# A zero-tile warm-up for TensorE, idle turns taken out, and graph 2's score tiles in two banks, in a two-layer graph network on one core

## The chip, the cores and the metric

The kernel runs on one core of one Trainium2 chip. The metric is the device time of one execution in microseconds (us), as the median of several runs. TensorE (PE) multiplies, VectorE (DVE), ScalarE (ACT) and GpSimd (POOL) do elementwise work, and SyncE (SP) issues most of the transfers. PE's matmuls write to eight PSUM banks of 128 x 512 float32.

## The reference, cut to what matters

32 graphs of 256 nodes with 256 features go through two layers, all in float32:

```python
# layer 0: masked attention
Q, K, V = x @ Wq, x @ Wk, x @ Wv
sc = where(adj == 0, -inf, Q @ K.T * scale)       # all-masked rows: 0
y  = x + (softmax(sc) @ V) @ Wo + bo
x  = layer_norm(y, gamma0, beta0)
# layer 1: neighbour means in two directions
for j in (1, 2):
    m = (adj == j);  part_j = (m / (sum(m) + 1e-13)) @ x
out = relu(concat(part_1, part_2) @ W + b) + x
out = layer_norm(out, gamma1, beta1)
```

## The kernel before, in words

Nothing is tiled across cores; the graphs go through one after another, as a software pipeline written out by hand. Each engine has its own instruction list, and semaphores tie the lists together; the order of the work is the order in which each list is written.

**Weights first.** Wq (issued by SP) and Wk, Wv, Wo (issued by ACT) arrive by DMA. PE turns Wq and Wk by transposing matmuls against an identity tile `ident` (`turn_weight`, L401), DVE and ACT copy the turned halves out (L1114, L793), and `query_weights` (L419) forms Wq Wk^T, so that scores need one product fewer per graph. ACT and DVE split it into a high and a low part (L797, L911). Wv and Wo are joined in the same way (L401, L1121, L409). A float32 matmul stands in the trace as two instruction pairs (a weight load and a matmul each); a transposing one as one pair.

**Idle turns.** Ahead of the weights PE waits for `ident`, which POOL makes (L1256, L1258), and then calls `keep_busy(14)` (L394): 14 transposes of `ident` into a bank nobody reads. A second call, `keep_busy(4)`, stands behind `turn_prob(0, 0)`.

**One graph's attention.** PE: `query` (L460 to L465), `scores` (L384 to L388; two tiles of 128 rows, t = 0 and 1, into the two halves of one PSUM bank, with one semaphore `s_made` raised after both), `values` (same lines). DVE: `score` (L940) adds the mask, takes the row minimum and raises `scored` once per tile. ACT: `exponentials` (L709) turns the scores into probabilities, tile by tile. PE: `turn_prob` (L516) transposes them for graphs 0 to 3 (later graphs go through a DMA instead). ACT and DVE split values and probabilities (L716, L721, L911), and PE does `attention` (L384 to L388). DVE adds the residual (L978), POOL and ACT do the layer norm (L1271 to L1280, L678, L665), POOL scales (L1293, L1297), and ACT and POOL split the result (L737, L1304). Layer 1 follows: PE `neighbours` (L441) against the float masks of ACT (`float_mask`, L688), then `z_tiles`.

**Order around the change.** The first four graphs are written out call by call; from graph 5 a loop takes over, in which each step mixes the stages of five graphs. In the written-out part PE does `scores(0, 2)`, `values(0, 2)`, `turn_prob(0, 2)`, `query(0, 3)`, `attention(0, 2)`. ACT does, for the same stretch, `norm(0, 0, 0, t)`, `x_hi(0, 3)`, `float_mask(0, 0, 0)`, `exponentials(0, 2)`, `value_hi(0, 2)`, `prob_hi(0, 2)`, `h_high(0, 0)`. DVE does `attention_residual(0, 1, 1)`, `score(0, 2, 0)`, `score(0, 2, 1)`. SP's list has its own waits: it turns graph 1's mask by DMA (L289) when DVE has made it, and loads the next blocks of x (L259) behind that.

The functions that the change and the prediction touch:

Of the kernel before, what the change touches and what calls it, by code (L numbers as in the profile page):

```python
# [13 lines left out]
P = 128  # L14
# [5 lines left out]
def gnn_kernel(nc: bass.Bass, x, adj, Wq, Wk, Wv, Wo, bo, gamma0, beta0, W1, b1, gamma1, beta1, out):  # L20
    G, N, D = x.shape
# [11 lines left out]
    with ExitStack() as ctx:  # L33
        def sb(name, shape, dt=F32):
            return ctx.enter_context(nc.sbuf_tensor(name, shape, dt))

        def sem(name):
            return ctx.enter_context(nc.semaphore(name))
# [2 lines left out]
            return sb(name + "_hi", shape, F32R), sb(name + "_lo", shape, F32R)  # L41

        ident = sb("ident", [P, P])
        minus_half, eps_c = (sb(n, [P, T]) for n in ("minus_half", "eps_c"))
        edge_c = sb("edge_c", [P, 1])
        wq_s, wk_s, wv_s, wo_s = (sb(n, [P, C, D]) for n in ("wq_s", "wk_s", "wv_s", "wo_s"))
# [21 lines left out]
        neg_score = sb("neg_score", [P, T, N])  # L68
# [26 lines left out]
        BQ, BV, BS, BZ0, BZ1, BN0, BN1, BO0 = bank  # L95
# [12 lines left out]
        def q_bank(g):  # L108
            return BO0 if g == 0 else BQ

        def s_bank(g):
            return BN1 if g == 1 else BS

        def o_bank(g, t):
            return BZ0 if (g, t) == (1, 0) else BZ1 if g in (0, 1) and t == 1 else (o_end if g == LAST else o_ps)[t]
# [7 lines left out]
        def x_pair(g):  # L123
            return first_part(0) if g in (1, 3, HEAD + 1) else (xT_hi, xT_lo)
# [36 lines left out]
        def folded(g):  # L161
            return HEAD <= g < TAIL
# [7 lines left out]
        def natural(a, g):  # L170
            return a.rearrange("p (k j q) -> p j k q", k=C, q=Q) if folded(g) else a
# [10 lines left out]

        p_out, p_folded = sem("p_out"), sem("p_folded")
        p_in = [sem("p_in0"), sem("p_in1")]
        zeros_set, ident_set, const_set = sem("zeros_set"), sem("ident_set"), sem("const_set")
        wT_made, wqT_out, wkT_out, wvT_out, w_made, w_hi_set, w_ready = (
            sem(n) for n in ("wT_made", "wqT_out", "wkT_out", "wvT_out", "w_made", "w_hi_set", "w_ready"))

        xT_made, q_made, v_made, s_made, z_made, pT_made, o_made, nb_made = (
            sem(n) for n in ("xT_made", "q_made", "v_made", "s_made", "z_made",  # L190
                             "pT_made", "o_made", "nb_made"))

        q_hi_set, v_hi_set, xT_hi_set, pT_hi_set, nb_hi_set, h_hi_set = (
            sem(n) for n in ("q_hi_set", "v_hi_set", "xT_hi_set", "pT_hi_set", "nb_hi_set", "h_hi_set"))
# [4 lines left out]
        mask_n_set, no_edge_set, q_lo_set, v_lo_set, xT_lo_set, pT_lo_set, nb_lo_set = (  # L199
            sem(n) for n in ("mask_n_set", "no_edge_set", "q_lo_set", "v_lo_set",  # L200
                             "xT_lo_set", "pT_lo_set", "nb_lo_set"))
# [16 lines left out]
        def wait(eng, s, value):  # L218

            if not isinstance(value, int) or value > 0:  # L220
                eng.wait_ge(s, value)
# [23 lines left out]
        def turn_count(p, c):  # L245

            return 16 * p + 32 * (c // 2 + 1)
# [132 lines left out]
        def _(pe):  # L380
            def product(dst, terms, lo_set, count):

                for n, ((a_hi, _), (b_hi, b_lo)) in enumerate(terms):
                    pe.matmul(dst, a_hi, b_lo, start=(n == 0), stop=False)  # L384
                    pe.matmul(dst, a_hi, b_hi, start=False, stop=False)  # L385
                wait(pe, lo_set, count)
                for n, ((_, a_lo), (b_hi, _)) in enumerate(terms):
                    mm = pe.matmul(dst, a_lo, b_hi, start=False, stop=(n == len(terms) - 1))  # L388
                return mm

            def keep_busy(count):

                for _ in range(count):
                    pe.transpose(BO0[:, 0:P], ident[:, :], ident[:, :])  # L394

            def turn_weight(w, ps, halves):

                for e in halves:
                    for n in range(C):
                        turned_w = ps[:, e * D:(e + 1) * D].rearrange("p (k j q) -> p j k q", k=C, q=Q)  # L400
                        mm = pe.transpose(turned_w[:, n * C:(n + 1) * C, :, :],  # L401
                                          w[:, n, e * P:(e + 1) * P], ident[:, :])
                mm.then_inc(wT_made, 1)
# [9 lines left out]
            def query_weights(parts):  # L413

                for e in range(C):
                    pe.wait_ge(wqT_out, e + 1)
                    pe.wait_ge(wkT_out, e + 1)
                    for k in range(C):
                        mm = pe.matmul(parts[k], wqT[:, e, k * P:(k + 1) * P], wkT[:, e, :],  # L419
                                       start=(e == 0), stop=(e == C - 1))  # L420
                        if e == C - 1:
                            mm.then_inc(w_made, 1)
# [64 lines left out]
            def scores(p, c):  # L487

                x_hi, x_lo = x_pair(c)
                wait(pe, q_hi_set, p + c + 1)  # L490
                for t in range(T):
                    rows = slice(t * P, (t + 1) * P)
                    dst = s_bank(c)[:, t * N:(t + 1) * N]
                    mm = product(dst.rearrange("p (j k q) -> p j k q", k=C, q=Q) if folded(c) else dst,
                                 [((qT_hi[:, d, rows], qT_lo[:, d, rows]),
                                   (natural(x_hi[:, d, :], c), natural(x_lo[:, d, :], c))) for d in range(C)],
                                 q_lo_set, p + c + 1)
                mm.then_inc(s_made, 1)

            def values(p, c):  # L500
# [10 lines left out]
            def turn_prob(p, c):  # L511

                wait(pe, prob_set, T * (p + c + 1))
                for t in range(T):
                    for m in range(T):
                        mm = pe.transpose(BS[:, m * N + t * P:m * N + (t + 1) * P],  # L516
                                          prob[:, t, m * P:(m + 1) * P], ident[:, :])
                mm.then_inc(pT_made, 1)
# [32 lines left out]
            def neighbours(p, g):  # L551

                wait(pe, masks_set, J * (p + g + 1))
                for d in range(C):
                    nb_chunk(p, g, d)
# [16 lines left out]
            def step(p, c):  # L572
# [3 lines left out]
                query(p, c + 1)  # L576
                neighbours(p, c - 2)

            pe.wait_ge(ident_set, 1)
            keep_busy(14)  # L580
            for w_in, w, parts in ((wq_in, wq_s, wq_ps), (wk_in, wk_s, wk_ps)):
                pe.wait_ge(w_in, 16)
                for e in range(C):
                    turn_weight(w, parts[e], (e,))
            query_weights((BZ0[:, 0:D], BV[:, 0:D]))
            pe.wait_ge(vo_in, 32)
            turn_weight(wv_s, wv_ps, range(C))
# [5 lines left out]
            pe.wait_ge(w_ready, C + 1)  # L593
            values(0, 0)
            turn_prob(0, 0)
            keep_busy(4)
            scores(0, 1)
            pe.wait_ge(v_lo_set, 1)
            values(0, 1)
# [49 lines left out]
        def _(act):  # L649
# [8 lines left out]
            def flat(a):  # L658
                return a[:, :, :].rearrange("p c n -> p (c n)")
# [24 lines left out]
            def float_mask(p, c, j):  # L684

                wait(act, turned[c % 2], turn_count(p, c))
                wait(act, nb_made, C * (p + c - 1))
                act.activation(maskT[:, c % 2, :, j, :], mask_t[:, c % 2, j, :, :], ACT.Copy)\  # L688
                   .then_inc(masks_set, 1)
# [13 lines left out]
            def exponentials(p, c):  # L703

                if folded(c - 1):
                    wait(act, p_out, 16 * (p + c) - 16 * HEAD)
                for t in range(T):
                    wait(act, scored, T * (p + c) + t + 1)
                    act.activation(prob[:, t, :], neg_score[:, t, :], ACT.Exp, scale=-1.0,  # L709
                                   bias=neg_max[:, t:t + 1],  # L710
                                   accum_out=prob_sum[:, c % 2, t:t + 1]).then_inc(prob_set, 1)
# [11 lines left out]
            def x_hi(p, c):  # L723

                wait(act, xT_made, p + c + 1)
                act.activation(flat(x_pair(c)[0]), x_bank(c)[:, :], ACT.Copy).then_inc(xT_hi_set, 1)
# [93 lines left out]
                norm(0, 0, 0, t)  # L820
            act.wait_ge(v_made, 2)
            x_hi(0, 3)
            float_mask(0, 0, 0)
            exponentials(0, 2)
            value_hi(0, 2)
            prob_hi(0, 2)
            h_high(0, 0)
# [78 lines left out]
        def _(dve):  # L906
# [26 lines left out]

            def score(p, c, t):

                if t == 0:
                    dve.wait_ge(const_set, 3)
                    wait(dve, s_made, p + c + 1)
                    wait(dve, no_edge_set, p + c + 1)
                dve.tensor_tensor_reduce(out=neg_score[:, t, :], in0=s_bank(c)[:, t * N:(t + 1) * N],  # L940
                                         in1=no_edge[:, c % 2, t, :], scale=SCALE, scalar=3.0e38,
                                         op0=ALU.add, op1=ALU.min,
                                         accum_out=neg_max[:, t:t + 1]).then_inc(scored, 1)
# [142 lines left out]
            def step(p, c):  # L1086
# [22 lines left out]
                mask(p, c, 1, 1)  # L1109
                degrees(p, c - 1)  # L1110

            for e in range(C):
                dve.wait_ge(wT_made, e + 1)
                dve.tensor_scalar(wqT[:, e, :], wq_ps[e][:, e * D:(e + 1) * D], -1.0, None, ALU.mult)\  # L1114
                   .then_inc(wqT_out, 1)
# [289 lines left out]
```

## Time and profile before

| | |
|---|---|
| median of 3 runs | 359.5 us (359.4 to 359.66) |
| the profiled execution, own time | 360.12 us |
| its span, first to last instruction | 358.3 us |
| PE / DVE / ACT / POOL busy | 97% / 93% / 92% / 86% of the span |

How to read it: the span is what the profiler sees between the first and the last instruction; 1.82 us of the profiled execution's own time lie outside it. Times in the rows count from the span's start. "Idle before" is the time that an engine stood still ahead of a group, with what ended it. PE's matmuls are pipelined: the end of one is modelled and overlaps the start of the next, so the distance from start to start (here called the pitch) says what one costs in a stream, and the listed duration does not. PEld is PE's weight load, which overlaps its matmuls.

### The profile page before, as it was taken

What the parts mean: (1) busy time and instruction counts of PE and PEld (TensorE: products, weight loads), DVE (VectorE), ACT (ScalarE), POOL (GpSimd) and SP (SyncE); (2) the same over time, 40 slices, a digit from 0 to 9 for tenths busy, and PEclk for the clock granted to TensorE, in tenths of its full rate; (3) what the DMA queues carried; (4) which work ended last, traced back from release to release, by engine and by line L of the source; (5) the groups of instructions that cost most, each with busy time, mean ns of one, the idle gap of its engine ahead of it and who ended that gap; (6) DMA issues with size and microseconds to landing.
All of it is one profiled execution on the core that took longest, in us unless ns stands there. A gap on an engine that the chain in (4) does not pass through costs nothing.

```text
span 358.3 us, 10078 instructions
## 1 busy us (share of the span) xinstructions
PE 347.5 (97%) x2626; PEld 332.1 (93%) x2626; DVE 333.8 (93%) x1101; ACT 330.1 (92%) x840; POOL 307.1 (86%) x387
## 2 busy tenths in 40 slices
PE   8999999999999999999999999999999999999991
PEld 6998999999999999999999999999999999999881
DVE  2898789999999999999999999999999999999897
ACT  3678899999999999999999999999999999999963
POOL 0267588999999999999999999999999999999976
PEclk9999999999999999999999999999999999999998
DMA  7849556886767666666766767676666667663203
GB/s 206 235 118 164 103 161 165 162 192 175 191 176 188 160 176 178 179 178 178 187 166 176 179 175 186 164 189 169 179 173 175 178 178 181 179 172 90 61 0 118
DMA packets 134983, 58.75 MB, mean 164 GB/s; under 512 B 101168, under 2 KB 134960, under 8 KB 134960
## 3 DMA queue, kind: packets, MB, share of 16 engines
q1 hardware_dynamic: 133312, 57.31, 62.9%
q10 hardware_dynamic: 1648, 1.18, 1.1%
q8 instruction: 9, 0.15, 0.2%
q14 instruction: 14, 0.11, 0.2%
HBM read 34.60 MB, written 15.47 MB: 140 GB/s over the span
## 4 chain that ended last, share of the span: by engine, by line
PE 79%; POOL 7%; ACT 5%; DMA 3%; issue 2%; DVE 2%; SPq 0%; POOLq 0%; DVEq 0%; ACTq 0%
PE bank L388 17%; PE bank L385 17%; PE bank L384 17%; PE bank L441 14%; PE bank L461 4%; PE bank L465 4%; PE bank L460 4%; POOL y L1288 1%; POOL rstd L1274 1%; ACT y L665 1%; DMA wq_s<-in_L_gnn_Wq_dram 1%; POOL y L1324 1%; DMA prob_blocks<-prob_scratch 1%; ACT square L678 1%; ACT prob L709 1%
## 5 line engine op out<-in xcount | busy, mean ns | idle before, releaser
L665 ACT ACTIVATE y<-y,affine 128x256 f32<-128x256 f32 x122 | 66.3, 594 | 3.1 <-POOL affine L1280 3.1
L385 PE MATMUL bank<-w_hi,nb_hi 128*128 128x256 f32 x248 | 64.3, 282 | 0.0
L384 PE MATMUL bank<-w_lo,nb_hi 128*128 128x256 f32 x248 | 64.1, 281 | 0.0
L678 ACT ACTIVATE square<-y,ln_sum 128x256 f32<-128x256 f32 x122 | 61.4, 504 | 2.1 <-DVE y L966 0.6
L1317 POOL TENSOR_TENSOR x_bo<-x_s,bo_r 128x512 f32<-128x512 f32 x32 | 41.5, 1297 | 13.2 <-DMA bo_r<-in_L_gnn_bo_dram 10.1
L925 DVE TENSOR_SCALAR_CACHE_REDUCE mask_n<-adj_s 128x256 bf16<-128x256 int32 x128 | 51.2, 407 | 0.3
L388 PE MATMUL bank<-w_hi,nb_lo 128*128 128x256 f32 x248 | 49.9, 283 | 0.3 <-DVE nb_lo L911 0.2
L1274 POOL TENSOR_TENSOR rstd<-var_eps,minus_half 128x2 f32<-128x2 f32 x64 | 44.5, 696 | 5.0
L385 PEld LDWEIGHTS bank<-w_hi,nb_hi 128*128 128x128 f32 x248 | 46.7, 188 | 0.0
L384 PEld LDWEIGHTS bank<-w_lo,nb_hi 128*128 128x128 f32 x248 | 46.7, 188 | 0.0
L1304 POOL TENSOR_TENSOR h_lo<-h,h_hi 128x512 fp32r<-128x512 f32 x31 | 40.2, 1297 | 5.1 <-ACT h_hi L737 4.7
L1324 POOL TENSOR_TENSOR y<-y,gamma_r 128x512 f32<-128x512 f32 x30 | 38.9, 1296 | 6.0 <-ACT y L665 4.7
L1297 POOL TENSOR_TENSOR h<-y,beta_r 128x512 f32<-128x512 f32 x31 | 40.1, 1292 | 3.6 <-POOL y L1293 1.7
L1293 POOL TENSOR_TENSOR y<-y,gamma_r 128x512 f32<-128x512 f32 x31 | 40.3, 1298 | 2.6 <-ACT y L665 2.4
L911 DVE TENSOR_TENSOR nb_lo<-bank,nb_hi 128x512 fp32r<-128x512 f32 x62 | 41.8, 680 | 0.0
L688 ACT ACTIVATE maskT<-mask_t 128x512 fp32r<-128x512 bf16 x64 | 39.6, 622 | 0.1
L1288 POOL TENSOR_TENSOR y<-y,beta_r 128x512 f32<-128x512 f32 x30 | 38.9, 1298 | 0.1
L388 PEld LDWEIGHTS bank<-w_hi,nb_lo 128*128 128x128 f32 x248 | 38.2, 188 | 0.7 <-DVE nb_lo L911 0.7
L441 PE MATMUL bank<-maskT,h_hi 128*128 128x512 f32 x120 | 37.9, 397 | 0.0
L441 PE MATMUL bank<-maskT,h_lo 128*128 128x512 f32 x120 | 37.8, 396 | 0.0
L731 ACT ACTIVATE nb_hi<-bank 128x512 fp32r<-128x512 f32 x62 | 35.6, 583 | 0.4 <-PE bank L545 0.4
L709 ACT ACTIVATE prob<-neg_score,neg_max 128x256 f32<-128x256 f32 x64 | 32.0, 507 | 1.2 <-DVE neg_max L940 1.1
(160 smaller groups left out, 1236.8 us busy)
## 6 DMA issues: line engine op xcount, KB each, us to landing
adj_s<-in_adj_dram SPq DMA_DIRECT2D x32, 256.0 KB, 2.9
x_s<-in_x_dram SPq DMA_DIRECT2D x32, 256.0 KB, 2.8
x_blocks<-in_x_dram SPq DMA_DIRECT2D x126, 64.0 KB, 2.5
out_dram<-y SPq DMA_DIRECT2D x31, 256.0 KB, 2.2
prob_scratch<-prob SPq DMA_DIRECT2D x27, 256.0 KB, 2.2
prob_blocks<-prob_scratch SPq DMA_DIRECT2D x108, 64.0 KB, 2.3
mask_t<-mask_n SPq DMA_TRANSPOSE x64, 2.8
w_s<-in_L_gnn_W_dram SPq DMA_DIRECT2D x1, 512.0 KB, 4.6
```

Of the source, the lines that this page charges most:

```text
L384: pe.matmul(dst, a_hi, b_lo, start=(n == 0), stop=False)
L385: pe.matmul(dst, a_hi, b_hi, start=False, stop=False)
L388: mm = pe.matmul(dst, a_lo, b_hi, start=False, stop=(n == len(terms) - 1))
L441: mm = pe.matmul(nb_ps[d][:, :], part[:, m, d * P:(d + 1) * P], maskT[:, c % 2, m, :, :].rearrange("p j n -> p (j n)"), start=(n == 0 and ...
L665: act.activation(y, y, ACT.Identity, bias=affine[:, g % 2, layer, 0, t:t + 1], scale=affine[:, g % 2, layer, 1, t:t + 1]).then_inc(norm_se ...
L678: act.activation(square[:, T * layer + t, :], ends(layer, g)[t][:, 0:D] if g >= late(layer) else y[:, t, :], ACT.Square, scale=-float(D), ...
L911: return dve.tensor_tensor(lo, full, hi.bitcast(F32), ALU.subtract)
L925: dve.tensor_scalar(mask_n[:, c % 2, t, j, :], adj_s[:, c % 2, t, :], float(j + 1), DEGREE_EPS, ALU.is_equal, ALU.add, accum_out=degree[:, ...
L1274: pool.tensor_tensor(rstd[:, root(layer, g), :], var_eps[:, root(layer, g), :], minus_half[:, :], ALU.pow)\
L1288: pool.tensor_tensor(y, y, over_tiles(beta1_r), ALU.add).then_inc(out_set, 1)
L1317: pool.tensor_tensor(x_bo[:, g % 2, :, :], x_s[:, g % 2, :, :], over_tiles(bo_r), ALU.add)\
L1324: pool.tensor_tensor(y, y, over_tiles(gamma1_r), ALU.mult).then_inc(scaled1, 1)
```

## The change

It makes a zero tile `blank` as DVE's first instruction, and lets PE begin with 17 float32 matmuls of it, each with 128 x 128 weights and 64 moving columns, in place of the 14 transposes of `ident`. PE waits for `ident` behind them. Three transposes of `ident` are put between the turning of Wk and `query_weights`. The four idle turns behind `turn_prob(0, 0)` are dropped. Graph 2's second score tile goes to bank BN1 instead of the second half of BS, a semaphore `s_first` tells when the first tile is made, and DVE's `score` of graph 2 waits tile by tile. On ACT, `exponentials(0, 2)` moves ahead of `float_mask(0, 0, 0)`.

```diff
+        blank = sb("blank", [P, P])
...
-        def s_bank(g):
-            return BN1 if g == 1 else BS
+        def s_bank(g, t=0):
+            return BN1 if g == 1 or (g, t) == (2, 1) else BS
...
+            def warm_up(count):
+
+                for _ in range(count):
+                    pe.matmul(BO0[:, 0:P // 2], blank[:, :], blank[:, 0:P // 2], start=True, stop=True)
...
-                    dst = s_bank(c)[:, t * N:(t + 1) * N]
+                    dst = s_bank(c, t)[:, t * N:(t + 1) * N]
...
+                    if c == 2 and t == 0:
+                        mm.then_inc(s_first, 1)
                 mm.then_inc(s_made, 1)
...
+            pe.wait_ge(blank_set, 1)
+            warm_up(17)
             pe.wait_ge(ident_set, 1)
-            keep_busy(14)
             for w_in, w, parts in ((wq_in, wq_s, wq_ps), (wk_in, wk_s, wk_ps)):
                 pe.wait_ge(w_in, 16)
                 for e in range(C):
                     turn_weight(w, parts[e], (e,))
+            keep_busy(3)
             query_weights((BZ0[:, 0:D], BV[:, 0:D]))
...
             turn_prob(0, 0)
-            keep_busy(4)
             scores(0, 1)
...
             x_hi(0, 3)
+            exponentials(0, 2)
             float_mask(0, 0, 0)
-            exponentials(0, 2)
             value_hi(0, 2)
...
             def score(p, c, t):
 
-                if t == 0:
+                if c == 2:
+                    dve.wait_ge((s_first, s_made)[t], (1, c + 1)[t])
+                    dve.wait_ge(no_edge_set, c + 1)
+                elif t == 0:
                     dve.wait_ge(const_set, 3)
                     wait(dve, s_made, p + c + 1)
                     wait(dve, no_edge_set, p + c + 1)
-                dve.tensor_tensor_reduce(out=neg_score[:, t, :], in0=s_bank(c)[:, t * N:(t + 1) * N],
+                dve.tensor_tensor_reduce(out=neg_score[:, t, :], in0=s_bank(c, t)[:, t * N:(t + 1) * N],
...
+            dve.memset(blank[:, :], 0.0).then_inc(blank_set, 1)
             for e in range(C):
                 dve.wait_ge(wT_made, e + 1)
```

## Rows read from the trace of the kernel before

**Rows 1.** Busy time by stretch, all engines: stretch, length, PE, PEld, DVE, ACT, POOL, clock

```profile
50.00:330.00 280.00, 280.00 (x2155) 270.01 (x2153) 273.17 (x916) 274.82 (x700) 261.11 (x322) 1.00 0.68 176
```

**Rows 2.** What PE waited for, longest first: total us, times, longest

```profile
PE bank L394 <- POOL ident L1258: 1.5, 1, 1.5
PE bank L516 <- ACT prob L709: 0.8, 1, 0.8
```

**Rows 3.** Timeline of PE, the first 12 us: start, us, instructions

```profile
1.52 3.25 PE L394 MATMUL bank<-ident 128*128 128x128 f32 x14 [1.52 <-POOL ident L1258]
4.88 1.12 PE L401 MATMUL bank<-ident,wq_s 128*128 128x128 f32 x4
5.79 1.06 PE L401 MATMUL bank<-ident,wk_s 128*128 128x128 f32 x4
6.99 2.16 PE L419 MATMUL bank<-wkT,wqT 128*128 128x256 f32 x8
8.99 0.60 PE L401 MATMUL bank<-ident,wv_s 128*128 128x128 f32 x4
```

**Rows 4.** Durations of single PE instructions, lines L401 and L419: min/median/max ns

```profile
L401 PE MATMUL bank<-ident,wk_s x4: 421/422/422, 5.8 to 6.4; 128*128 128x128 f32 x4
L401 PE MATMUL bank<-ident,wv_s x4: 273/273/273, 9.0 to 9.3; 128*128 128x128 f32 x4
L401 PEld LDWEIGHTS bank<-ident,wk_s x4: 231/231/231, 5.6 to 6.2; 128*128 128x128 f32 x4
L419 PEld LDWEIGHTS bank<-wkT,wqT x8: 190/190/330, 7.0 to 8.6; 128*128 128x128 f32 x8
```

**Rows 5.** Timeline of POOL and ACT, the first 10 us

```profile
0.73 0.20 POOL L1256 MEMSET ident<- 128x128 f32 x1 [0.29 <-POOLq L1394]
1.18 0.29 POOL L1258 TENSOR_SCALAR_AFFINE_SELECT ident<-ident 128x128 f32<-128x128 f32 x1 [0.25 <-POOL ident L1256]
6.46 0.81 ACT L793 ACTIVATE wkT<-bank 128x256 f32<-128x256 f32 x2 [1.86 <-PE bank L401]
```

**Rows 6.** DMA issues of the weights: KB each, us from issue to landing (wq and wk issued at 0.73)

```profile
wk_s<-in_L_gnn_Wk_dram ACTq DMA_DIRECT2D x1, 256.0 KB, 4.6
wq_s<-in_L_gnn_Wq_dram SPq DMA_DIRECT2D x1, 256.0 KB, 4.1
```

**Rows 7.** Timeline of PE, 17 to 29.4 us

```profile
17.57 0.60 PE L394 MATMUL bank<-ident 128*128 128x128 f32 x4
17.92 0.36 PE L384 MATMUL bank<-first_lo,qT_hi 128*128 128x256 f32 x1
...
26.04 0.40 PE L388 MATMUL bank<-xT_hi,qT_lo 128*128 128x256 f32 x2
...
26.75 0.40 PE L388 MATMUL bank<-xT_hi,qT_lo 128*128 128x256 f32 x2
...
28.17 0.40 PE L388 MATMUL bank<-wvo_hi,xT_lo 128*128 128x256 f32 x2
29.34 0.66 PE L516 MATMUL bank<-ident,prob 128*128 128x128 f32 x4 [0.77 <-ACT prob L709]
```

**Rows 8.** Timeline of ACT, 20 to 30.1 us

```profile
20.20 0.51 ACT L709 ACTIVATE prob<-neg_score,neg_max 128x256 f32<-128x256 f32 x1 [0.35 <-DVE neg_max L940]
...
27.55 0.61 ACT L688 ACTIVATE maskT<-mask_t 128x512 fp32r<-128x512 bf16 x1
28.19 0.51 ACT L709 ACTIVATE prob<-neg_score,neg_max 128x256 f32<-128x256 f32 x1
...
29.09 0.19 ACT L709 ACTIVATION_READ_ACCUMULATOR prob<-neg_score,neg_max 128x1 f32 x1
29.19 0.58 ACT L716 ACTIVATE v_hi<-bank 128x512 fp32r<-128x512 f32 x1
30.03 0.60 ACT L721 ACTIVATE pT_hi<-bank 128x512 fp32r<-128x512 f32 x1 [0.26 <-PE bank L516]
```

**Rows 9.** Timeline of DVE, 19 to 34 us

```profile
19.73 0.42 DVE L940 CUSTOM_DVE_ANT_0 neg_score<-bank,no_edge 128x256 f32<-128x256 f32 x1 [0.39 <-issue]
...
27.04 0.08 DVE L978 DVE_READ_ACCUMULATOR y<-bank,inv_sum,x_bo 128x1 f32 x1
27.72 0.42 DVE L940 CUSTOM_DVE_ANT_0 neg_score<-bank,no_edge 128x256 f32<-128x256 f32 x1 [0.60 <-issue]
...
33.02 0.73 DVE L1025 STREAM_TRANSPOSE bank<-x_blocks 128x512 f32<-128x512 f32 x1
```

**Rows 10.** Timeline of SP, 24 to 31 us

```profile
24.95 2.51 SPq L289 DMA_TRANSPOSE mask_t<-mask_n  x2
...
28.64 2.02 SPq L259 DMA_DIRECT2D x_blocks<-in_x_dram  x4
```

More of the change, by code:

```diff
@@ L184, in gnn_kernel @@
         p_in = [sem("p_in0"), sem("p_in1")]
-        zeros_set, ident_set, const_set = sem("zeros_set"), sem("ident_set"), sem("const_set")
+        blank_set, zeros_set, ident_set, const_set = (sem(n) for n in ("blank_set", "zeros_set", "ident_set", "const_set"))
         wT_made, wqT_out, wkT_out, wvT_out, w_made, w_hi_set, w_ready = (
@@ L191, in gnn_kernel @@
                              "pT_made", "o_made", "nb_made"))
+        s_first = sem("s_first")
         q_hi_set, v_hi_set, xT_hi_set, pT_hi_set, nb_hi_set, h_hi_set = (
```

## The prediction

> **What bounds the kernel now.** I read the busy times by stretch first. From 50 to 330 us PE is busy in all 280.00 us, DVE in 273.17 and ACT in 274.82 [rows 1]: PE sets the pace of the loop, and the others have 5 to 7 us to spare over these 280. So a microsecond by which PE comes earlier into the loop is a microsecond at the end, as long as the other engines come earlier too. The loop itself is not touched. All that can change lies in the first 50 us, and the list of PE's waits names its two largest: 1.5 us for the identity tile at the start, and 0.8 us for graph 2's probabilities [rows 2]. There is a loss that no wait shows: at the start PE runs at the lower of its two clock levels. The granted-clock column prints 1.00 there, but the same transposing matmul takes 422 ns at 5.8 us and 273 ns at 9.0 us [rows 4]. Eight L419 instructions take 2.00 us from 6.99 to 8.99 [rows 3], one at the low and seven at the high level, so the clock rose from 1.2 to 2.4 GHz at about 7.4 us, when PE had been at work since 1.52 us with two short breaks.
>
> All sums below are made against the profiled execution (360.12 us). It stands 0.62 above the median of the runs, 359.5, and I take the differences over to the median.
>
> **The idle turns behind graph 0's probabilities.** Four transposes start at 17.57, the next work at 17.92 [rows 7]; with a pitch of 0.11 they take 0.44 us. PE waits for nothing there, so all later PE work up to its next wait comes 0.44 earlier. The other engines follow by less: ahead of graph 1's scores DVE idled 0.39 and ahead of its exponentials ACT idled 0.35 [rows 8, 9], and no engine can come earlier by much more than its own idle time. I take 0.38 for DVE's and ACT's chain (residual, statistics, norm) up to graph 2.
>
> **Graph 2's scores and the moved exponentials.** Before: DVE is free at 27.12 and starts the score at 27.72, although both tiles were made at 27.15 by PE's record [rows 7, 9]; ACT does a float mask from 27.55 and the exponentials from 28.19 to 29.28 [rows 8]; PE starts to turn the probabilities at 29.34, after 0.77 us idle [rows 7]. After: the first tile is made at about 26.44 less 0.44, so s_first is no wait, and DVE starts when free, at 27.12 - 0.38 = 26.74. Its 0.42 end at 27.16. ACT comes to the exponentials where the mask stood, 27.55 - 0.38 = 27.17. Both are there together: the exponentials run from about 27.2 for 1.09 us to 28.3, and PE turns at 28.36 instead of 29.34, a gain of 0.98 us that contains the 0.44. Either part alone brings less: with the mask in front ACT is not free before 28.19 - 0.38 = 27.8, and if the old wait keeps its idle time, DVE's first tile is done at 27.72 - 0.38 + 0.42 = 27.8. The two other edits of this group cost nothing: bank BN1 is next written by the neighbours' matmuls after the turn, and the second wait of DVE is for a tile made at 26.71, while DVE is busy with the first until 27.08. The float mask now stands ahead of `value_hi` and `prob_hi`; `value_hi` starts near 28.7 instead of 29.19, and `prob_hi` waits for PE's turn in any case (30.03 before [rows 8], 29.2 after). The mask's own readers, the neighbours' matmuls and SP's third mask transpose, come over 2 us later.
>
> **What is late next.** SP starts graph 1's mask transpose at 24.95 as soon as DVE has made the mask, and graph 4's blocks of x behind it at 28.64 [rows 10]; that list comes only 0.38 earlier. The blocks are turned by DVE at 33.02 [rows 9]; their last part is issued near 30.2 and lands some 2.4 us later, at 32.6. With 0.38 off it lands at 32.2, where DVE would want it at 33.02 - 0.98 = 32.04. I take 0.15 off the gain: **0.83 us** for the middle. Its lower bound is 0.4, if DVE's unexplained 0.60 us of idle time [rows 9] stays in front of the score; its upper bound is 0.44 + 0.77 = 1.2, where PE's wait goes altogether.
>
> **The warm-up.** Its start: POOL's memset of the same size takes 0.20 us from 0.73 [rows 5]. DVE's should end near 0.93, and PE starts at 0.95 instead of 1.52. Its length is the unknown. 17 float32 matmuls are 34 weight loads and 34 matmuls. The weights land at 0.73 + 4.1 = 4.84 [rows 3, 6], so a pitch up to 3.89/34 = 0.114 us fits. The lower bound: the 128-column transpose has a pitch of 0.213 at the low clock (4 in 0.91 from 4.88 to 5.79, first one slower [rows 3]), and half the columns give 0.107, so 3.6 us, ending at 4.6. The upper bound: the weight load limits. A non-transposing load lasts 330 ns at the low clock against 231 for a transposing one [rows 4], and no row has a stream with so few columns behind each load; the pitch could be that of the transposes with their whole load, 0.213. I take the lower one, because every stream in the trace so far has had a pitch that follows its columns, but with little confidence. What the Trainium skill has in "TensorE: Matmul & The Clock Gate", section "LDWEIGHTS (loading the stationary operand)", the loaded columns over 1.2 GHz, would be an estimate of 107 ns for each load and would put the end at the same 4.6.
>
> **What the clock gives back.** If it is high when the weights land: Wq's transposes from 4.88 have a pitch of 0.11; Wk lands at 5.33 [rows 6], the second of its transposes ends at 5.80, and ACT copies from there instead of 6.46 [rows 5]. `query_weights` starts 0.53 after the copy's start, as before, at 6.33, and takes 1.83 instead of 2.00, ending at 8.16 against 8.99: 0.82 us. The three extra turns take 0.33 then and end at 6.2, hidden behind ACT's copy; at the low clock they take 0.64 and end at 7.29, 0.3 behind the old start of `query_weights`. If the clock rises only 0.57 us earlier, at 6.83, because PE starts that much earlier, the two nearly cancel and the start gives 0.1. Bounds: 0.82 gained, 0.1 lost. One trace cannot say when the clock rises in the next execution, and I take the middle, **0.4 us**.
>
> **Forecast.** 359.5 - 0.83 - 0.4 = 358.3 us. Chance 0.3.
>
> **Rival 1: the clock is high before the weights.** All 0.82 come: 359.5 - 0.83 - 0.82 = 357.85. For it: PE has work for 4 us ahead of the weights. Against it: with 3.0 us of transposes ahead of the weights the clock was still low at 6.4 [rows 3, 4]. Chance 0.15. The Trainium skill's section "Part 4: PE-mode transpose" of the same page says that transposes do not engage the full clock; by that rule the zero tile's real products would be what was missing, and this rival would be the likeliest. This trace speaks against the rule: the clock rose at about 7.4 us when PE had done 22 transposes and hardly one product.
>
> **Rival 2: the filler overruns a little.** With a pitch between the bounds, 0.16, the 34 pairs end near 3.96 + 17 x 0.16 = 6.7 (a clock that rises at 6.83 counted in), or near 5.8 with an early clock. From the filler's end to that of `query_weights` it takes 3.25 us at the high clock (5 x 0.11 + 0.32 to the copy, 0.53, 1.83). So it ends at 9.1 to 9.9, and the start loses 0.1 to 0.9, which gives the middle's gain back: 359.3 on the whole. Chance 0.22.
>
> **Rival 3, the other side: the weight loads set the warm-up's pitch.** At 0.213 the filler has done 27 pairs when the clock rises at 6.83, and the other 7 at 0.107 end it at 7.6. The turning of the weights, which have lain there since 4.84, starts 2.7 us late, and `query_weights` ends at 10.85, 1.86 late. 359.5 + 1.86 - 0.83 = 360.5. It decides from a pitch of 0.196 on, where the loss exceeds the gain by 0.72. For it speaks the longer load [rows 4]; against it, that loads have never been seen to limit. Chance 0.18.
>
> **Rival 4: the middle gives half.** DVE's 0.60 us of idle time with no releaser stays, or another transfer binds: 0.4 there and 0.2 at the start, 358.9. Chance 0.15.
>
> **Range and chances.** A measurement of this kernel can tell about 0.2% (0.72 us) from no change, so faster means under 358.8. The forecast nearly always, rival 1 always, and rivals 2 and 4 sometimes, come to 0.47; slower (over 360.2) is nearly all of rival 3 and a little of rival 2, 0.19; the rest is 0.34. The range from 357.6 to 360.3 leaves out the upper half of rival 3.
>
> **What would show it.** In the changed profile: the first PE instruction near 0.95; L401's first start at 4.88 (the filler fits) or later (rivals 2 and 3), and the pitch of the 34 pairs; the duration of L401's Wk transposes, 273 or 422 ns; the start of the L401 on Wv, 8.2 (rival 1), 8.6 (forecast), over 9.5 (rivals 2, 3). The distance from there to `turn_prob` of graph 2 was 20.35 us and should be 19.37; PE's wait ahead of it should be 0.3 instead of 0.77 by the record, and DVE's gap before graph 2's score should go. I am wrong if the gain is in neither place, or if PE has waits in the loop.

## The result: 1.1% slower

The changed kernel takes 363.44 us (median of 6 runs, 363.19 to 363.98), the kernel before 359.58 us beside it (6 runs). The ratio is 1.0114, with a 95% interval of 1.0100 to 1.0127. Forecast were 358.3 us and a range of 357.6 to 360.3; the measured time lies above its upper end. The profiled execution took 363.21 us, with a span of 361.4 against 358.3.

PE's timeline of the changed kernel, the first 14 us, in the columns of [rows 3]:

```profile
1.05 7.52 PE L396 MATMUL bank<-blank 128*128 128x64 f32 x34 [1.05 <-DVE blank L1125]
8.36 1.06 PE L408 MATMUL bank<-ident,wq_s 128*128 128x128 f32 x4
9.21 1.06 PE L408 MATMUL bank<-ident,wk_s 128*128 128x128 f32 x4
10.06 0.85 PE L401 MATMUL bank<-ident 128*128 128x128 f32 x3
10.71 2.54 PE L426 MATMUL bank<-wkT,wqT 128*128 128x256 f32 x8
13.08 0.60 PE L408 MATMUL bank<-ident,wv_s 128*128 128x128 f32 x4
```

The filler does not end with the weights' landing at 4.8 us but at 8.36: 34 pairs in 7.31 us are 0.215 us each, not 0.107 (the first takes 0.27, the others 0.213). And the clock is still low behind it. Durations of single PE instructions, as in [rows 4]:

```profile
L396 PEld LDWEIGHTS bank<-blank x34: 288/333/338, 1.0 to 8.0; 128*128 128x128 f32 x34
L396 PE MATMUL bank<-blank x34: 421/421/476, 1.0 to 8.1; 128*128 128x64 f32 x34
...
L408 PE MATMUL bank<-ident,wk_s x4: 421/421/421, 9.2 to 9.9; 128*128 128x128 f32 x4
...
L408 PE MATMUL bank<-ident,wv_s x4: 272/272/273, 13.1 to 13.4; 128*128 128x128 f32 x4
```

No filler pair and none of the turns of Wq and Wk ran at the high level, and of L426 only the last part did. The spacing of L426's instructions puts the rise from 1.2 to 2.4 GHz at 12.0 us, 11 us after PE began, against 7.4 before. Wv's transposes, with which the start ends, come at 13.08 instead of 8.99: 4.09 us late. Of these, 3.48 are the filler's end (8.36 instead of 4.88), 0.24 the three extra turns (from Wq's first transpose to L426 it is 2.35 us instead of 2.11), and 0.37 is L426 itself, which ran longer at the low level (2.37 us instead of 2.00).

At graph 2's turn the middle did what was forecast. ACT's and PE's timelines there answer to [rows 7, 8]:

```profile
31.39 0.51 ACT L719 ACTIVATE prob<-neg_score,neg_max 128x256 f32<-128x256 f32 x1
...
32.40 0.61 ACT L698 ACTIVATE maskT<-mask_t 128x512 fp32r<-128x512 bf16 x1
32.92 0.57 ACT L726 ACTIVATE v_hi<-bank 128x512 fp32r<-128x512 f32 x1
33.39 0.57 ACT L731 ACTIVATE pT_hi<-bank 128x512 fp32r<-128x512 f32 x1
```

```profile
31.85 0.40 PE L390 MATMUL bank<-wvo_hi,xT_lo 128*128 128x256 f32 x2
32.54 0.66 PE L525 MATMUL bank<-ident,prob 128*128 128x128 f32 x4 [0.29 <-ACT prob L719]
```

DVE's timeline (compare [rows 9]):

```profile
30.72 0.08 DVE L991 DVE_READ_ACCUMULATOR y<-bank,inv_sum,x_bo 128x1 f32 x1
30.92 0.42 DVE L953 CUSTOM_DVE_ANT_0 neg_score<-bank,no_edge 128x256 f32<-128x256 f32 x1
```

PE's wait for graph 2's probabilities fell from 0.77 to 0.29 us, DVE's gap ahead of the score from 0.60 to 0.12. From Wv's transposes to the turn of these probabilities it is 32.54 - 13.08 = 19.46 us, where 19.37 was forecast and 20.35 stood before. To the last turn of probabilities it is 322.81 instead of 323.72, so 0.91 us of gain reach the tail. 4.09 - 0.91 = 3.2 us is the difference of the spans, 3.1. The timed medians differ by more, 3.9 us: the profiled execution of the kernel before stood 0.5 us above its median, and its clock rose later than in five other traces with the same start (last section). The loop is unchanged; busy time from 50 to 330 us, as in [rows 1]:

```profile
50.00:330.00 280.00, 280.00 (x2154) 269.97 (x2153) 273.27 (x917) 275.00 (x702) 261.22 (x323) 1.00 0.68 176
```

### The profile page after: what moved, and what is told of

It is laid out like the page before. It is cut to its first block, busy times and chain, and to the rows that moved or that the text cites. A ratio compares the mean times of both kernels' runs of the same rounds, so it can differ in the third digit from the quotient of the medians.

```text
span 361.4 us, 10119 instructions
## 1 busy us (share of the span) xinstructions
PE 351.8 (97%) x2645; PEld 337.1 (93%) x2645; DVE 334.0 (92%) x1102; ACT 330.1 (91%) x840; POOL 307.2 (85%) x387
## 4 chain that ended last, share of the span: by engine, by line
PE 85%; POOL 6%; ACT 3%; SPq 1%; issue 1%; DVE 1%; DMA 1%; POOLq 0%; DVEq 0%; ACTq 0%
PE bank L390 18%; PE bank L387 18%; PE bank L386 18%; PE bank L448 14%; PE bank L468 4%; PE bank L472 4%; PE bank L467 4%; PE bank L396 2%; POOL y L1302 1%; POOL rstd L1288 1%; POOL y L1338 1%; ACT y L675 1%; PE bank L554 1%; POOL y L1307 1%; POOL h L1311 1%
```

## The experiments

All times are beside the kernel before on the same chip, where it had a median of 359.8 to 360.0 us and single runs from 358.85 to 361.15. The distances given are from Wv's transposes to the turn of probabilities of graph 2, of graph 3, and to the last one (before: 20.35, 30.08, 323.72; the changed kernel: 19.46, 29.47, 322.81). In one execution's trace they do not depend on when the clock rose.

### The two halves alone

**Start only**: the changed kernel with

```diff
+            keep_busy(4)
             scores(0, 1)
...
-            exponentials(0, 2)
             float_mask(0, 0, 0)
+            exponentials(0, 2)
```

and graph 2's scores in one bank with one semaphore, as before.

> The start of the change alone: 17 float32 products of the zero tile with 64 columns, and the three extra turns; the rest is the kernel before. Theory A (parts are independent): Wv's transposes start near 13.1 us, 4.1 later than before, and the time is 4.1 us over the kernel before, 363.7 us. Rival B: part of the lateness is absorbed by the waits of the middle, 3.1 to 3.6 us over.

Measured: 364.14 us, ratio 1.0119 (1.0098 to 1.0141), which is 4.2 us. Wv's transposes came at 12.96, and the clock rose at 11.8. Time and place are A's: the whole loss is in the start. The distances are 20.23, 30.06 and 323.39: with the middle as before, the late start alone shortens the last one by 0.33 us. So of the 0.91 us in the changed kernel, 0.33 come with the late start. In the timed runs the middle's share is not clear of zero there (ratio 1.0119 without it, 1.0114 with it).

**Middle only**: the changed kernel with the old start:

```diff
-            pe.wait_ge(blank_set, 1)
-            warm_up(17)
             pe.wait_ge(ident_set, 1)
+            keep_busy(14)
...
-            keep_busy(3)
             query_weights((BZ0[:, 0:D], BV[:, 0:D]))
```

> The middle of the change alone: the start is that of the kernel before (14 transposes of the identity tile, no three extra turns), everything from graph 0's probabilities on is that of the changed kernel. Theory A (the loss is all in the start, the middle gave what was forecast): Wv's transposes start at 8.99 as before, graph 2's probabilities are turned near 28.4 instead of 29.34, and the time is 0.8 to 1.0 us under the kernel before, 358.6 us. Rival B (the middle's gain in the changed kernel is only slack bought by the late start, in which transfers had landed long before): the turn comes near 28.9 and the time is 0.3 to 0.5 us under.

Measured: 359.47 us, ratio 0.999 (0.9978 to 1.0003), so 0.4 us under, not clear of zero: B's time. The distances are 19.49, 29.76 and 323.77. So the turn of graph 2 is as early as in the changed kernel, which is A's, but 0.5 us of the gain are lost up to graph 3, and the rest behind it. Who holds PE there is seen in the waits of this kernel from 28 to 39 us and in DVE's timeline:

```profile
PE bank L525 <- ACT prob L717: 0.8, 2, 0.5
```

```profile
31.93 0.73 DVE L1036 STREAM_TRANSPOSE bank<-x_blocks 128x512 f32<-128x512 f32 x1 [0.54 <-DMA x_blocks<-in_x_dram]
...
40.99 0.73 DVE L1036 STREAM_TRANSPOSE bank<-x_blocks 128x512 f32<-128x512 f32 x1 [0.40 <-DMA x_blocks<-in_x_dram]
```

DVE waits 0.54 us for graph 4's blocks of x and 0.40 for graph 5's. In this trace the clock had risen by 5.0 us, before any product (L426): PE's whole past was transposes.

```profile
6.42 1.97 PE L426 MATMUL bank<-wkT,wqT 128*128 128x256 f32 x8 [0.35 <-ACT wkT L801]
8.22 0.60 PE L408 MATMUL bank<-ident,wv_s 128*128 128x128 f32 x4
```

Wk's took

```profile
L408 PE MATMUL bank<-ident,wk_s x4: 272/273/293, 5.5 to 5.8; 128*128 128x128 f32 x4
```

and Wv's came at 8.22, the 0.8 us that the prediction had worked out for a clock that is high when the weights land.

### What kept the clock low

**Nine products of 64 columns** (`warm_up(9)`), else the changed kernel.

> The changed kernel with 9 instead of 17 products of the zero tile, still with 64 moving columns: 18 pairs at 0.215 us fill 1.05 to 4.9 us, so they end as the weights land. Theory A (a stream in which each load is followed by only 64 columns doesn't raise the clock): Wq's transposes start near 4.95 at the low level, stay low to the end of query_weights, the clock rises near 8.6, and Wv's transposes start near 9.7; time 359.2 to 359.4 us, 0.2 to 0.4 under the kernel before. Rival B (the clock rose late only because the filler was long or by chance of the moment): the clock rises at 7.4 or earlier, Wv's transposes at 9.1 or earlier, 358.0 to 358.7 us.

Measured: 360.55 us, ratio 1.0015 (1.0003 to 1.0027). The filler ended with Wq's transposes at 5.12, the clock rose at 8.2, Wv's transposes came at 9.55, near A's figures. The time is 0.5 us over, where A had it a little under. The profiled execution was the slowest of the ten, 361.65 us; in it graph 4's blocks landed 3.9 us behind their last issue and DVE waited:

```profile
34.65 0.73 DVE L1038 STREAM_TRANSPOSE bank<-x_blocks 128x512 f32<-128x512 f32 x1 [1.97 <-DMA x_blocks<-in_x_dram]
```

That accounts for this execution; what put the median over is not shown.

**Nine products of 128 columns:**

```diff
-            warm_up(17)
+            warm_up(9)
...
-                    pe.matmul(BO0[:, 0:P // 2], blank[:, :], blank[:, 0:P // 2], start=True, stop=True)
+                    pe.matmul(BO0[:, 0:P], blank[:, :], blank[:, 0:P], start=True, stop=True)
```

> As the kernel with 9 products, but each moves 128 columns of the zero tile. A pair's pitch should stay at 0.215 us, since the load already takes that, so the filler again ends near 4.95. Theory A (the moved columns decide): the clock rises at 7.4 us or earlier, Wv's transposes start between 8.2 and 9.1, time 357.8 to 358.7 us. Rival C (zero data don't raise the clock, whatever their number): the clock rises near 8.6, Wv's transposes near 9.7, 359.2 us, the same as with 64 columns.

Measured: 359.73 us, ratio 0.9987 (0.9970 to 1.0005), 1.0 us under the kernel with 64 columns. The filler took as long (Wq at 5.05, 0.22 us a pair), although twice the columns moved; the clock rose at 7.1, Wv's transposes came at 8.99, both as A says; the time is not A's (357.8 to 358.7), and 0.5 us over C's. One trace each does not settle what raises the clock, since the rise moves from execution to execution. The next two bear on it.

**Seventeen products of 128 columns**, the changed kernel with the second line of that diff only.

> The changed kernel with the same 17 products of the zero tile, but 128 instead of 64 moving columns each; the start-to-start distance of the 34 pairs should be the same 0.215 us at the low clock, since the load already takes that. Theory A (the share of moved columns decides whether the clock rises): the clock rises during the filler, at 8 us or earlier, the last pairs come at half the distance, the filler ends before 8.4, and Wv's transposes start between 10.3 and 11.6 instead of 13.1; time 361.0 to 362.3 us. Rival C (zero data never raise the clock): all as in the changed kernel, the clock rises near 12, Wv's transposes at 13.1, 363.4 to 364 us.

Measured: 360.8 us, ratio 1.0033 (1.0015 to 1.0051), 2.6 us better than the changed kernel with as many products of the same zeros. The slowest of its eight runs (362.35) is faster than each run of the changed kernel and of the start alone (363.19 and up), so this is no chance of one execution. PE's timeline and its durations:

```profile
1.05 6.24 PE L396 MATMUL bank<-blank 128*128 128x128 f32 x34 [1.05 <-DVE blank L1125]
7.12 0.60 PE L408 MATMUL bank<-ident,wq_s 128*128 128x128 f32 x4
```

```profile
L396 PE MATMUL bank<-blank x34: 274/421/579, 1.1 to 7.0; 128*128 128x128 f32 x34
```

The shortest, 274 ns, is a matmul at the high level: the clock rose in the filler, at 5.6 us by the spacing, and the last 13 pairs came every 0.112 us. Wv's transposes stand at 10.31 as A said; the time is a little under A's.

**Seventeen products of the identity, 64 columns:**

```diff
             pe.wait_ge(blank_set, 1)
+            pe.wait_ge(ident_set, 1)
             warm_up(17)
-            pe.wait_ge(ident_set, 1)
...
-                    pe.matmul(BO0[:, 0:P // 2], blank[:, :], blank[:, 0:P // 2], start=True, stop=True)
+                    pe.matmul(BO0[:, 0:P // 2], ident[:, :], ident[:, 0:P // 2], start=True, stop=True)
```

> As the changed kernel, but the 17 products take the identity tile instead of the zero tile, still with 64 moving columns, and so wait for it until 1.5 us. Theory A (moved columns decide): the clock stays low through the filler, which ends near 8.9, and rises near 12 or later; Wv's transposes start near 13.6. Rival C (zero data were at fault): the clock rises during the filler, at 8 us or earlier, and Wv's transposes start before 11.5. The identity is mostly zeros itself, so a late rise would leave some room for C.

Measured: 362.87 us in one run. Durations of the filler and of the first turns:

```profile
L396 PE MATMUL bank<-ident x34: 421/421/443, 1.6 to 8.7; 128*128 128x64 f32 x34
...
L408 PE MATMUL bank<-ident,wk_s x4: 421/421/421, 9.7 to 10.4; 128*128 128x128 f32 x4
```

No filler matmul and none of Wk's was at the high level; the clock rose at 10.9, Wv's transposes came at 12.79. 34 narrow pairs left the clock low, with zeros and with the identity (which is mostly zeros itself); wide pairs of the same pitch raised it with zeros. So the width made the difference here, and zero data did not stand in the way. The rise came earlier behind the filler than A had it, 10.9 instead of 12.

### The parts of the middle

**Turns out**: the kernel before without `keep_busy(4)`.

> The kernel before, only without the four idle turns behind graph 0's probabilities. By the prediction's sum DVE and ACT follow by 0.38 us: from Wv's transposes to the turn of graph 2's probabilities 19.97 us instead of 20.35. Rival: nothing, since the wait for ACT takes it all, 20.35. The same counting says 19.46 for the whole middle.

Measured: 359.61 us in one run; distances 20.39, 30.02, 323.72. The rival's number came out: nothing. PE's work came 0.44 earlier and PE then waited that much longer. Why DVE's and ACT's chain did not follow in this execution is seen in POOL's timeline, where the residual's operand of graph 2 waits for its load:

```profile
23.25 1.29 POOL L1316 TENSOR_TENSOR x_bo<-x_s,bo_r 128x512 f32<-128x512 f32 x1 [1.36 <-DMA x_s<-in_x_dram]
```

That load was issued at 19.32 and landed 3.9 us later; in the kernel before it took 2.9 us and POOL waited for DVE. So this trace does not tell what the turns are worth when the load lands as before.

**Exponentials first**: the kernel before with `exponentials(0, 2)` ahead of `float_mask(0, 0, 0)`.

> The kernel before, only with ACT's exponentials of graph 2 ahead of the float mask of graph 0. By the prediction the score is then what comes last: its first tile is done at 28.16 and ACT would be free at 27.6, so almost nothing is won, 20.35 to 20.25 us from Wv's transposes to the turn of graph 2's probabilities. Rival F (DVE's 0.60 us of idle time ahead of the score is not in every execution): 0.4 us won, 19.9 us.

Measured: 359.93 us in one run; distance 20.36. Nothing, as expected: ACT waited 0.54 us for the score. DVE's gap ahead of it was there again, 0.61 us:

```profile
27.30 0.42 DVE L940 CUSTOM_DVE_ANT_0 neg_score<-bank,no_edge 128x256 f32<-128x256 f32 x1 [0.61 <-issue]
```

**Two banks**: the kernel before with `s_bank(c, t)`, `s_first` and the tile by tile waits.

> The kernel before, only with graph 2's second score tile in bank BN1, the semaphore for the first tile and the tile by tile waits. By the prediction the float mask then keeps ACT busy until 28.1, so nothing is won: 20.35 to 20.25 us from Wv's transposes to the turn of graph 2's probabilities, but DVE starts the score right behind the residual, without 0.60 us of idle time. Rival: DVE's idle time stays in front of the score, which would mean that it had nothing to do with the bank or the wait.

Measured: 359.11 us in one run (the clock had risen by 5.1); distance 20.21, 0.14 won. DVE started the score 0.12 behind the residual's end:

```profile
26.27 0.08 DVE L990 DVE_READ_ACCUMULATOR y<-bank,inv_sum,x_bo 128x1 f32 x1
26.47 0.42 DVE L952 CUSTOM_DVE_ANT_0 neg_score<-bank,no_edge 128x256 f32<-128x256 f32 x1
```

So the gap belongs to the wait for the second tile or to the one bank, and goes with them; which of the two was not tried. Alone, the three edits bring -0.04, -0.01 and 0.14 us, all of them 0.89, as the sum had it; no run has two of the three.

### What held back the middle's gain

**Early blocks**: the middle only, and on SP

```diff
             load_blocks(0, 3)
+            sp.wait_ge(xT_made, 3)
+            load_blocks(0, 4)
             sp.wait_ge(mask_n_set, 2 * T * J)
             turn(1)
...
-            sp.wait_ge(xT_made, 3)
-            load_blocks(0, 4)
```

> The middle alone, and SP loads graph 4's blocks of x right after graph 3's, as soon as graph 2's are turned, ahead of the wait for graph 1's mask. Theory A (what takes back part of the middle's gain is that these blocks land late): DVE's wait for the blocks ahead of turning graph 4 goes, the distance from Wv's transposes to the turn of graph 3's probabilities falls from 29.8 us in the middle-only kernel to 29.1 to 29.3 (30.1 before), and the time is 0.9 us or more under the kernel before. Rival D (ACT's or POOL's own chain binds just behind): the distance stays above 29.5 and the time is that of the middle alone, 0.5 us under.

Measured: 359.23 us, ratio 0.9987 (0.9976 to 0.9997), 0.5 us under, less than A's 0.9. The distances are 19.44, 29.21 and 323.18: the wait at graph 3 is gone as expected, but of 0.87 won there only 0.54 reach the end. In time this is hardly told from the middle alone (0.4 under): what the early blocks are worth is seen in the distances, not in the timed runs. The next transfer takes the rest; waits from 39 to 47.5 us:

```profile
DVE bank L1036 <- DMA x_blocks<-in_x_dram: 0.7, 1, 0.7
...
PEld bank L390 <- DVE nb_lo L919: 0.6, 1, 0.6
```

**A repaired start with early blocks**: the changed kernel with nine products of 128 columns, without `keep_busy(3)`, and with that SP edit.

> The changed kernel with 9 products of the zero tile with 128 columns, without the three extra turns, and with graph 4's blocks of x loaded early. Theory A (the three causes are the overlong filler, its few columns, the late blocks): about 1.0 us from the middle and 0.2 from the earlier start of PE's work, which moves the rise of the clock 0.5 us ahead on average: 1.0 to 1.4 us under the kernel before. Rival: the start gives nothing, since the clock rises by chance of the moment, and the time is that of the early-blocks kernel within 0.2 us.

Measured: 359.23 us, ratio 0.9985 (0.9970 to 0.9999), 0.5 us under: the rival. The start gives nothing that can be told from zero. Wv's transposes came at 8.91 here and at 8.99 in the kernel with nine wide products, but at 8.12 to 8.56 in five of six traces with the old 14 transposes, so there was little to win.

**Both loads early**: that kernel with eight products, and

```diff
             load(0, 4)
+            sp.wait_ge(xT_made, 4)
+            load_blocks(0, 5)
             sp.wait_ge(mask_n_set, 3 * T * J)
...
-            sp.wait_ge(xT_made, 4)
-            load_blocks(0, 5)
```

> As the kernel named best, with graph 5's blocks of x also loaded ahead of the wait for a mask (graph 2's), and 8 instead of 9 products of the zero tile. Theory A (in best the middle's gain is still held back by graph 5's blocks, for which DVE waited 0.4 to 0.7 us): DVE's wait ahead of turning graph 5 goes, PE's wait of 0.5 to 0.6 us behind nb_lo at graph 1's z tiles falls to 0.1 or less, the distance from Wv's transposes to the last turn of probabilities falls from 323.1 to 322.7 us or less (323.7 before), and the time is 1.0 us or more under the kernel before. Rival E (ACT or POOL hold DVE at the same point): the distance stays at 323.0 or more, and the time is 0.6 us under, as in best.

Measured: **358.25 us, ratio 0.9958 (0.9944 to 0.9972)**, 1.5 us under the kernel before: the time and the waits are A's, the distance is E's. DVE's wait for graph 5's blocks and PE's behind `nb_lo` are gone. The distance to the last turn did not fall further, 323.11: in this trace graph 2's x landed late (POOL waited 1.49 us for it), which cost 0.54 us at graph 2's turn, as much as is won again behind graph 3:

```profile
23.60 1.29 POOL L1330 TENSOR_TENSOR x_bo<-x_s,bo_r 128x512 f32<-128x512 f32 x1 [1.49 <-DMA x_s<-in_x_dram]
```

Whether the early blocks won those 0.54 us, or the late graph 2 left all later loads more time, one trace does not tell.

That the timed runs gained 1 us more than with the kernel named best while the two profiled spans do not differ that way (357.5 and 357.7) is left open; late landings in single executions are a possible cause, not a shown one. This kernel also differs from the one named best in two things, the blocks and one product of the filler, so the gain cannot be put down to the blocks alone.

## Why the prediction was wrong

**What bounds the kernel**: right. The loop stayed bound by PE, and what PE gained or lost before it came out at the end.

**The warm-up's length: the step that failed.** The term was 34 x 0.107 = 3.6 us; it measured 7.3 us. I took the lower end because all streams in the trace had a pitch that follows their columns, but all of them moved 128 columns or more behind each load. A pair with 64 columns takes 0.213 us at the low level, as one with 128 columns does, so the columns do not set it. That the load of the 128 x 128 weights does, as rival 3 had it, is the nearest reading, and the longer load in [rows 4], 330 ns against 231, pointed to it; no run changed the size of the weights, so a least time of the matmul itself is not excluded. By the Trainium skill, "TensorE: Matmul & The Clock Gate", section "LDWEIGHTS (loading the stationary operand)", a load of 128 columns would take an estimated 107 ns. By that figure a pair with 64 columns would have fitted into 0.107 us; this trace has 0.213, and the measurement decides.

**What the clock gives back: failed too, and on the other side of both bounds.** The sum took 0.4 us of gain between 0.82 gained and 0.1 lost. The clock rose at 12.0, later than in any case that was worked out: the 34 narrow pairs had not raised it in 7.3 us. Rival 3 had the right pitch, but with a clock that rises at 6.83 regardless of what PE does; that made its loss 1.86 us instead of 4.09 and its time 360.5 instead of 363.4, and so the range missed. The 2.23 us between the two losses are what the low level cost. The same page of the Trainium skill says in its section "Part 4: PE-mode transpose" that transposes do not engage the full clock; the trace of the middle-only kernel disagrees, where the clock was high by 5.0 us behind transposes alone. It is the replaced transposes that raised the clock, and their replacement that did not. Rival 1 was the opposite of what happened.

**The trace that the sums start from.** Its clock rose at 7.4. In the five other traces with the same start it had risen by 5.9 or earlier, and Wv's transposes came 0.4 to 0.9 us earlier than its 8.99. So a good part of the 0.82 us that an early clock could give was already in most executions of the kernel before, and with it in the median from which it was subtracted.

**The three extra turns**: they took 0.64 us of PE's time, as worked out for the low level, and 0.24 of it on the path, where 0.3 was worked out.

**Rival 2's sum** does not come out: 34 pairs of 0.16 us from 0.95 end at 6.4 us, before a clock that rises at 6.83, and not at 6.7. It does not change which way the prediction failed.

**The idle turns, the exponentials, the two banks**: the sum of 0.98 at graph 2's turn measured 0.89, and each edit alone brought little. What the idle turns give alone stays open (20.39 against 20.35, in one trace with a late load).

**What is late next**: right in place, mis-sized where the start is not late. Blocks that land late took 0.15 in the sum; in the changed kernel 0.91 of the gain survives, 0.33 of which the late start alone brings, but with the old start 0.5 was lost at graph 3 and the rest behind it. There PE waited behind `nb_lo` at graph 5's blocks in the early-blocks kernel, which the sum did not have, and in some executions graph 2's x is a third one. The middle alone is worth 0.4 us and is not clear of zero; no timed run shows the 0.83.

## What to carry to other kernels

A filler is an instruction stream like any other, and its pitch need not follow its columns: here float32 matmuls of 64 columns with 128 x 128 weights cost as much as those of 128 columns (0.213 us a pair at the low level) and, unlike these, did not raise the clock. Check it by the first real instruction behind it, which must start when its data land, and by the duration of that instruction, which shows the clock level. When a wait in a pipelined prologue is taken out, follow each DMA queue's list with the same shift: transfers that are issued behind another wait may not come earlier, and then take gain back, as graph 4's blocks did with the old start. Before a loss seen in one trace is put into a sum, look at a second trace of the same kernel.

## What was not expected of the hardware

How early the clock rises is not a property of the kernel: behind the same 14 transposes from 1.52 us it rose at 7.4, by 5.0, by 4.9, at 5.9, at 5.9 and by 5.1 us in six traces (the kernel before, middle only, early blocks, turns out, exponentials first, two banks), which is worth up to 0.9 us of 359.5 (Wv's transposes at 8.12 to 8.99). Behind narrow products it rose at 12.0, 11.8, 10.9 and 8.2, each time only after the transposes had begun at 8.4, 8.4, 8.9 and 5.1; behind wide ones at 5.6 in the filler itself and, behind the shorter fillers and the transposes that followed them from about 5 us, at 7.1, 7.0 and 6.4.
